# Zeros cleared outside the first stage, and TensorE kept turning the identity in four waits

**Profiler page.** The page is one execution under the profiler, slowest core; times in us unless marked ns, Lnnn a source line. Parts: engine busy times, 40 slices in busy tenths (PEclk is TensorE's granted clock), DMA queues, the critical chain, the costliest instruction groups (busy, mean ns, idle before and its releaser), DMA issues. The chain is left out here.

```text
span 632.4 us, 15168 instructions
## 1 busy us (share of the span) xinstructions
PE 564.0 (89%) x5243; PEld 432.3 (68%) x5244; DVE 391.5 (62%) x1239; ACT 363.7 (58%) x740; POOL 201.8 (32%) x389
## 2 busy tenths in 40 slices
PE   4999979888999999999999999999778599999930
PEld 2676657664776677667767766776547499999930
DVE  3699957335665576776656865767657535454524
ACT  2466536457676667657665766676343655666603
POOL 3033212002221222133232324232353335555532
PEclk9999979889999999999999999999779899999975
DMA  4589982210265246425633652450065111111132
GB/s 102 164 270 294 213 194 52 50 47 4 50 147 135 63 98 147 113 45 146 157 88 69 155 138 70 106 156 9 3 159 151 41 28 52 45 47 46 46 118 91
DMA packets 30727, 64.93 MB, mean 103 GB/s; under 512 B 5556, under 2 KB 16572, under 8 KB 30668
## 3 DMA queue, kind: packets, MB, share of 16 engines
q1 hardware_dynamic: 28244, 59.61, 37.3%
q0 software_dynamic: 2144, 4.43, 2.6%
q10 hardware_dynamic: 280, 0.11, 0.1%
HBM read 50.36 MB, written 13.78 MB: 101 GB/s over the span
## 5 line engine op out<-in xcount | busy, mean ns | idle before, releaser
L453 POOL TENSOR_TENSOR rstd<-vare,minus_half 128x1 f32<-128x1 f32 x80 | 44.1, 551 | 224.0 <-DVE vare L1402 223.0
L717 PE MATMUL ps<-ring,PT 125*64 125x128 f32 x1536 | 95.9, 279 | 0.0
L580 PE MATMUL ps<-ctxT,t 128*64 128x500 f32 x360 | 91.4, 600 | 0.5 <-ACT t L1099 0.4
L717 PEld LDWEIGHTS ps<-ring,PT 125*64 125x64 f32 x1536 | 85.0, 139 | 3.5 <-issue 1.2
L1020 PE MATMUL ps<-ctxT 128*128 128x128 f32 x560 | 70.6, 280 | 0.0
L1020 PEld LDWEIGHTS ps<-ctxT 128*128 128x128 f32 x560 | 66.8, 195 | 0.5
L705 PEld LDWEIGHTS ps<-kc,P 128*125 128x125 f32 x384 | 48.4, 197 | 22.1 <-issue 15.9
L705 PE MATMUL ps<-kc,P 128*125 128x128 f32 x384 | 57.6, 295 | 5.6 <-ACT P L1217 3.3
L1051 ACT ACTIVATE PT<-ps 125x512 f32<-125x512 f32 x64 | 37.9, 593 | 39.6 <-PE ps L705 39.6
L1276 ACT ACTIVATE ctxT<-ring 128x512 f32 x70 | 40.1, 621 | 34.7 <-PE ps L1020 31.1
L1051 ACT ACTIVATE ctxT<-ps 128x500 f32<-128x500 f32 x94 | 47.0, 614 | 6.9 <-PE ps L574 6.9
(11 more groups left out here) (302 smaller groups left out, 1100.4 us busy)
## 6 DMA issues: line engine op xcount, KB each, us to landing
ring<-in_ctx SPq DMA_DIRECT2D x16, 1344.0 KB
P<-mask_scaled SPq DMA_DIRECT2D x32, 375.0 KB, 5.7
routed<-zeros SPq DMA_DIRECT2D x4, 1950.0 KB, 13.7
ring<-in_ctx SPq DMA_DIRECT2D x16, 156.0 KB
ctxT<-routed SPq DMA_DIRECT2D x35, 65.0 KB, 1.9
wdown<-in_L_ffn_Wdown SPq DMA_DIRECT2D x4, 512.0 KB, 4.3
ring<-expert_out SPq DMA_DIRECT2D x3, 512.0 KB
t<-in_x SPq DMA_DIRECT2D x28, 28.0 KB
```

The lines of the kernel that those rows point to most:

```text
L453: nc.gpsimd.tensor_tensor(rstd[:, v:v + 1], vare[:, v:v + 1], minus_half[:], ALU.pow).then_inc(LN[k]["rs"], 1)
L580: m = nc.tensor.matmul(ps[HALF * b:HALF * (b + 1), third, 0:4 * SP], q[:, HALF * b:HALF * (b + 1)], ctxT[:, (t + 2) % RINGT, b, 4 * SP * t ...
L717: m = nc.tensor.matmul(acc[HALF * b:HALF * (b + 1), :], PT[0:SP, c, HALF * b:HALF * (b + 1)], ctx_in[t % RING][0:SP, SC * b + c, :], start ...
```

**Starting point.**

| What | Value |
|---|---|
| median of 3 runs | 629.89 us (629.77 to 633.9) |
| the profiled execution's own time | 634.35 us |
| span of the profile | 632.4 us |
| TensorE busy | 564.0 us (89%) |
| VectorE busy | 391.5 us (62%) |
| ScalarE busy | 363.7 us (58%) |
| VectorE busy, 30 to 40 us and 85 to 95 us | 9.78 us and 6.33 us of 10 |
| DMA share, 40 to 80 us and 200 to 300 us | 1.02 to 1.06, and 0.47 |
| granted TensorE clock, 450 to 455 us | 0.50 |
| granted TensorE clock, 465 to 475 us | 0.66 |
| granted TensorE clock, 500 to 505 us | 0.57 |

**Task.**

```python
x = _layernorm(x + _L0_attn_ref(x, qkv_w, qkv_b, proj_w, proj_b))      # 16 heads of 8
x = _layernorm(x + _L0_xattn_ref(x, ctx_1024, ctx_1024, mask))         # 1500 keys
x = _layernorm(x + _L0_ffn_ref(x, weight_fp8, bias, ...))              # x rounded to fp8
x = _layernorm(x + _L1_attn_ref(x, W1q, ..., ln_w, ln_b))              # scores without softmax
x = _layernorm(x + _L1_xattn_ref(x, ctx_1024, Wq, bq, Wk, bk, Wv, bv)) # 1500 keys
x = _layernorm(x + _L1_ffn_ref(x, wg, bg, Wgate, Wup, Wdown))          # top 2 of 8 experts
```

**Modification.** The four transfers that clear `routed` leave the loop that loads x in the first stage. They become eight of half the size (CLEARS = 2 * QT = 8), one behind the mask load of each of the first eight steps of the fused stage. The four context loads move up: one at every second x tile from the tenth on. The semaphore for the first weights is split in three (qkv weights, two biases, the rest), the biases are issued ahead of the projection weights, and TensorE, ScalarE and VectorE wait for the part that they use. TensorE gets `keep_busy(n)`, n transposes of the identity into PSUM whose result nobody reads: 10 ahead of the first stage, 8 in each of its first four steps, 14 and 18 in two places of the tail, and 24 ahead of the expert stage.

```diff
@@ -172,7 +172,7 @@
         pool_nudge = sb("pool_nudge", [128, U])
         hm = kc[:, K_HM:K_HM + HG]
 
-        w_k, w_a, w_c, w_dn, w_gt, w_up = sems("w", "constants a c down gate up")
+        w_k, w_q, w_b, w_a, w_c, w_dn, w_gt, w_up = sems("w", "constants qkv biases a c down gate up")
         mk_in, mk_sc, mk_out, pads, setup = sems("s", "mask_loaded mask_scaled mask_stored pads setup")
         wt_pe, wt_act, wt_dve = sems("wt", "pe act dve")
         moe_pe, moe_act, moe_dve = sems("moe_w", "pe act dve")
@@ -275,18 +275,20 @@
         gathered = [(s, 16) for s in x_ld + [mk_in]]
         rows_in = [32 * T // U + 16] * U + [32]
         qz, QZ = sem("quant"), 6
-        W_A, W_C, Z_ALL = 16 * 6, 16 * 26, 16 * (T // U + 2)
+        CLEARS = 2 * QT
+        CLEARED = U * ZERO // CLEARS
+        W_A, W_C, Z_ALL = 16 * 3, 16 * 26, 16 * (CLEARS + 2)
         STEPS = range(0, T)
 
 
         @block.sync
         def _(sp):
             nc.sync.dma_start(kc[:], consts).then_inc(w_k, 16)
-            nc.sync.dma_start(qkv_w[:], a["L0_attn_qkv_w"]).then_inc(w_a, 16)
-            nc.sync.dma_start(proj_w[:], a["L0_attn_proj_w"]).then_inc(w_a, 16)
+            nc.sync.dma_start(qkv_w[:], a["L0_attn_qkv_w"]).then_inc(w_q, 16)
             for v, n in ((a["L0_attn_qkv_b"][0:C], BQ), (a["L0_attn_qkv_b"][C:2 * C], BK)):
                 src, dst = col(v, n)
-                nc.sync.dma_start(dst, src).then_inc(w_a, 16)
+                nc.sync.dma_start(dst, src).then_inc(w_b, 16)
+            nc.sync.dma_start(proj_w[:], a["L0_attn_proj_w"]).then_inc(w_a, 16)
             for v, n in ((a["L0_attn_qkv_b"][2 * C:3 * C], R_BV), (a["L0_attn_proj_b"], R_PB)):
                 nc.sync.dma_start(rows[:, n, :], v.partition_broadcast(128)).then_inc(w_a, 16)
             sp.wait_ge(pads, 1)
@@ -345,14 +347,14 @@
                     es = slice(EX // U * n, EX // U * (n + 1))
                     nc.sync.dma_start(wdown[:, es, :, :].rearrange("p e c h -> p e (c h)"),
                                       a["L1_ffn_Wdown"][es, :, :].rearrange("e d h -> d e h")).then_inc(w_dn, 16)
-                elif n < 2 * (T // U):
-                    z = n - T // U
-                    nc.sync.dma_start(routed[ZERO * z:ZERO * (z + 1), :].rearrange("(p k r) c -> p k (r c)", p=128, r=ZR),
-                                      zeros[:].rearrange("p r c -> p (r c)").unsqueeze(1).to_broadcast([128, ZERO // 128 // ZR, ZR * (C + 2)])
-                                      ).then_inc(RS["zero"], 16)
-                else:
-                    load_ctx(n - 2 * (T // U))
-
+                elif n % 2:
+                    load_ctx((n - T // U) // 2)
+
+
+            def clear_routed(z):
+                nc.sync.dma_start(routed[CLEARED * z:CLEARED * (z + 1), :].rearrange("(p k r) c -> p k (r c)", p=128, r=ZR),
+                                  zeros[:].rearrange("p r c -> p (r c)").unsqueeze(1).to_broadcast([128, CLEARED // 128 // ZR, ZR * (C + 2)])
+                                  ).then_inc(RS["zero"], 16)
 
             rows_pad = TOP * T * (HALF - N)
             for b in range(2):
@@ -366,6 +368,8 @@
                 if i >= RING:
                     load_ctx(i)
                 load_mask(i)
+                if i < CLEARS:
+                    clear_routed(i)
             for dst, name, used, landed in ((wgate, "L1_ffn_Wgate", T - 2, w_gt), (wup, "L1_ffn_Wup", T - 1, w_up)):
                 sp.wait_ge(YS["pv"], used)
                 nc.sync.dma_start(dst.rearrange("p e c d -> p (e c) d"), a[name].rearrange("e (c p) d -> p (e c) d", p=128)
@@ -604,6 +608,11 @@
                     pe.wait_ge(XS["ctA"], 4)
                 scores(XS, tr[1][:, X0T, :], 0, third)
 
+            def keep_busy(n):
+
+                for _ in range(n):
+                    nc.tensor.transpose(ps[:, 4, 0:128], ident, ident)
+
             def step_a(r, u):
                 tick = U * r + u if isinstance(r, int) else None
                 i, j, k, l = (U * r + u - n for n in (0, 1, 3, 4))
@@ -620,7 +629,7 @@
                     xd = twice[q2].rearrange("p (b w) -> p b w", b=2)
                     pe.wait_ge(a_xT, j + 1)
                     if isinstance(j, int) and j == 0:
-                        pe.wait_ge(w_a, W_A)
+                        pe.wait_ge(w_q, 16)
                     wait(pe, a_oT, i - 4)
                     nc.tensor.matmul(ps[:, 7, 0:128], qkv_w[:, 0:C], xT, start=True, stop=True).then_inc(a_q, 1)
                     wait(pe, a_vb, j)
@@ -669,6 +678,8 @@
                             m = nc.tensor.matmul(ps[HALF * b:HALF * (b + 1), 2 + g, 0:HG * N], qT[h, HALF * b:HALF * (b + 1)],
                                                  keys[q2][h, b, :, :].rearrange("p h n -> p (h n)"), start=True, stop=True)
                     m.then_inc(a_s, 1)
+                if isinstance(r, int) and r == 0:
+                    keep_busy(8)
                 if tick == T + 3:
                     first_scores(0)
                 if live(l):
@@ -677,6 +688,8 @@
                 if live(k):
                     transposes(1)
                 if live(l):
+                    if isinstance(l, int) and l == 0:
+                        pe.wait_ge(w_a, W_A)
                     pe.wait_ge(a_oT, l + 1)
                     if live(i):
                         pe.wait_ge(a_xT, i + 1)
@@ -696,6 +709,8 @@
                     nc.tensor.transpose(ps[:, 4, 128:256], xwk_in[:], ident)
                     nc.tensor.transpose(ps[:, 4, 256:384], xwq[:], ident)
                     nc.tensor.transpose(ps[:, 4, 384:384 + EX], wg_in[:], ident[0:EX, 0:EX]).then_inc(wt_pe, 1)
+            pe.wait_ge(w_k, 16)
+            keep_busy(10)
             pipeline(pe, step_a, 4, 2)
 
 
@@ -905,6 +920,8 @@
                 m.then_inc(YS["s"] if third == 2 else YS["third"], 1)
 
             logit(T12)
+            pe.wait_ge(YS["PTd"], T13 + 1)
+            keep_busy(14)
             pe.wait_ge(CS["ao"], T14 + 1)
             pe.wait_ge(qz, QZ * (T15 + 1))
             nc.tensor.transpose(P_TR[:, 0:128], sent[1][:, T15, 0:C], ident)
@@ -949,6 +966,7 @@
             nc.tensor.transpose(P_O, on2, ident).then_inc(YS["ot"], 1)
             pe.wait_ge(YS["oT"], T13 + 1)
             nc.tensor.matmul(P_OV, oT2, xwv[:], start=True, stop=True).then_inc(YS["vm"], 1)
+            keep_busy(18)
             pe.wait_ge(YS["p"], T14 + 1)
             pe.wait_ge(YS["res"], T13 + 1)
             probabilities(0, YS, P[1], T14)
@@ -1000,6 +1018,8 @@
             counting(5)
             for n in range(EX + 8, 3 * EX):
                 moe(n)
+            pe.wait_ge(moe_act, 3 * EX)
+            keep_busy(24)
 
 
             def step_e(r, u):
@@ -1079,7 +1099,7 @@
                 if live(j):
                     act.wait_ge(a_q, j + 1)
                     if isinstance(j, int) and j == 0:
-                        act.wait_ge(w_a, W_A)
+                        act.wait_ge(w_b, 32)
                     nc.scalar.activation(t128[1][:, 6 + q2, :], ps[:, 7, 0:128], ACT.Identity,
                                          bias=cols[:, BQ:BQ + 1]).then_inc(a_qT, 1)
                 if live(p):
@@ -1290,7 +1310,7 @@
         @block.vector
         def _(dve):
 
-            dve.wait_ge(w_a, W_A)
+            dve.wait_ge(w_b, 32)
             dve.wait_ge(setup, 1)
 
             def stats(v, src, n, s_st=ln_st):
```

**Estimate beforehand.** In the first stage VectorE sets 4.94 us per tile, until x loads come late behind the zeros. Terms 7 + 2 + 2 - 1 = 10 us took 629.89 to 620 us, range 614 to 626 us.

**Outcome.** Run time went down by 1.2%.

| kernel | median, us (lowest to highest, runs) | ratio to before (95% interval) |
|---|---|---|
| before, in the runs beside the change | 631.92 (629.77 to 633.90, 7) | 1 |
| the change | 623.62 (621.21 to 627.01, 7) | 0.9878 (0.9842 to 0.9914) |

The change takes 8.3 us less by the medians, and 1.2% less by the ratio, whose interval means 5.4 to 10.0 us. The profiled execution of the changed kernel took 622.00 us (span 620.1 us), that of the kernel before 634.35 us (span 632.4 us).

A forecast was written before the change was run, and what follows sets the result against it.

The forecast's parts named there:

- the zeros: First stage, near its end: without the clears queued ahead, two or three late x tiles return 2.7 us each, about 7 us.
- the dummies at the beginning: First stage, start: dummy transposes bring TensorE's faster clock earlier, 0.8 us for each of about three tiles, less delay: 2 us.
- the clears in the fused stage: Fused stage, using about half its DMA time: eight clears of half the size cost 1 us.
- the dummies of the tail: Tail, two waits: full speed behind them is worth about 2 us each, 2 us in all after losses.
- the wait ahead of the experts: Ahead of the experts, 4.74 us: 24 dummies outlast it by about what the first block gains, so nothing.
- a wait for VectorE: Tail: part of the time won by full clock speed turns into waits for VectorE, leaving 2 us in all.
- a collision with masks and context: Fused stage: clears delay mask and context loads some 3 us in eight steps, about 644 us; slower by over 1%: 0.04.

**Why the prediction was right, and where its terms were off.**

The main cause of the measured gain is that the zeros no longer stand ahead of the x loads in the queue. The transfers moved alone made the kernel 4.1 us faster (626.05 us against 630.14, ratio 0.9935, interval 0.9910 to 0.9961), which is half of what the whole change brought (623.62 us against 631.92, ratio 0.9878). With the zeros moved and the context loads left where they were it was the same (625.70 us, ratio 0.9925). The rest came only when dummies (transposes of the identity that nobody reads) and the split semaphores were added to the moved transfers, 2.5 to 3.7 us by two runs; alone they brought nothing that can be told (628.98 us against 630.14, ratio 0.9987).

The forecast was 620 us, 10 us off 629.89: 7 for the zeros, 2 for the dummies at the beginning, 2 for those of the tail, less 1 for the clears in the fused stage. That 623.62 us lies within its 614 to 626 us is in part luck. The two largest errors had the same sign, 3 us too much for the zeros and up to 2 us for the beginning; the other two terms erred the other way, as the dummies of the tail with the split semaphores brought 0.5 to 1.7 us more than they were given and the clears cost nothing. The base moved as well: the runs of before beside the change had a median of 631.92 us.

- **The zeros: mechanism right, size off.** The prediction gave them 7 us, from x tiles 7.67 us apart instead of 4.94 us; after the change the last ones lie 5.11 us apart. The step that failed is the size, read from one trace: that execution took 634.35 us, 4.46 us over the median it stands for. From the fourth to the last scores of the first stage it took 68.52 us there, 66.41 and 65.06 us in two other traces with the zeros in place, and 61.23 to 61.99 us in all five with the zeros moved. So, against the mean of those five, the zeros cost some 7, 5 and 3.6 us in this stage, and the trace was the worst of the three. The clock is a part of it: behind the late x the granted clock was 0.73 and 0.66 (85 to 95 us), and one group of scores took 1.64 us; in the changed kernel the clock was 1.00 there and every group took 0.98 us. In the trace of before the queue of SyncE (start, length, transfer) issued x like this:

```profile
46.02 0.54 SPq L350 DMA_DIRECT2D routed<-zeros  x1
...
59.02 0.76 SPq L298 DMA_DIRECT2D t<-in_x  x2
...
64.14 0.76 SPq L298 DMA_DIRECT2D t<-in_x  x2
```

  The last zeros are issued at 46.02 us, and the x tiles issued at 59.02 and 64.14 us are turned (transposed on TensorE) at 83.02 and 90.69 us, 24 and 26.6 us later. A load of x is issued when the turn four tiles before it has freed its buffer (58.69 and 63.81 us here), so it has some 20 us at 5.1 us per tile, and only what it takes beyond that is lost. Four clears of 1,950 KB are 7.8 MB, and the DMA share was 1.02 to 1.06 from 40 to 80 us: a load of 28 KB waits for what stands before it. Two and three context loads of 1,500 KB stood between the zeros and these x loads as well, but without the zeros they did no harm: with the zeros moved and the context loads at their old places the kernel took 625.70 us. Whether the zeros alone would have made x as late is not shown.

  The Trainium skill, page "DMA: Bandwidth & Descriptors", section "Queues, rings and completion order", says that on each DMA engine the descriptors of a ring are consumed in order. The trace agrees, with its 24 to 26.6 us for x.

- **The beginning: won in the first tiles, not to be told in the total.** The prediction gave the dummies at the beginning 0.8 us for each of three tiles, less what they delay, 2 us in all. TensorE did become faster there, 0.98 us instead of 1.77 for a group of scores. But the dummies also stand ahead of the first work: the first scores start at 11.15 us in the changed kernel and at 10.11 us in the same kernel without these dummies (at 10.93 and 9.96 us in two other traces with them). The fourth scores start at 26.21 and 27.39 us, the last ones at 88.20 and 88.64 us: 1.18 us were won, and 0.44 us was left at the end of the stage; most of the rest went ahead of one turn at 62.37 us, where TensorE stood idle for 0.75 us with the dummies and 0.18 us without. Without them the changed kernel took 623.58 us, which can't be told from 623.62, so the size is the step that failed; some 1 us is neither shown nor excluded. TensorE reaches its faster pace by itself, at the second, third or fourth scores (16.80 to 28.39 us in five traces without these dummies), and from then on VectorE sets the pace, busy 4.89 of 5 us. The split of the first semaphore had no run of its own: VectorE's first operation began at 9.24 to 9.49 us in four traces without it, at 9.54 and 9.32 us in two with it, and at 8.35 and 8.36 us in two more.

  The Trainium skill, page "TensorE: Matmul & The Clock Gate", Part 1, says that the default state is throttled and that activity releases the throttle, and that the number of slow matmuls at a start varies from run to run. The traces agree: the first group of scores without dummies always took 1.77 us, and the first fast one came at 16.80 to 28.39 us, in kernels that differ in other places.

- **The tail: about the right size on top of the moved transfers, wrong length on the way.** The prediction gave the two rows of dummies 2 us, let 18 of them outlast a wait of 3.05 us, and let 24 outlast the wait ahead of the experts. The 18 last 2.13 us, 0.12 us each, and leave 1.09 us of the wait; 24 last 2.84 us and leave two idle gaps of 1.11 and 0.72 us ahead of the first expert block, whose first 16 matmuls took 3.55 us, as slow as before (3.38). Behind 14 of them the granted clock still fell to 0.57 (442 to 446 us) in the change's trace, where it had been 0.50 before (450 to 456 us). With the waits filled (21, 26 and 40 dummies) it was 1.00 behind them, but then fell to 0.60 and 0.50 from 475 to 485 us, and the whole took 622.34 us, ratio 0.9882: nothing more. Where the clock stayed up, part of the gain did turn into a wait for VectorE, as predicted: 0.86 us in the changed kernel without the first dummies. From the logit of tile 12 to the fifth expert block the five traces with dummies in the tail take 65.65 to 68.16 us and the three without 69.76 to 71.31 us, so some 3.4 us in the mean (70.70 less 67.30). In the whole they brought, with the split semaphores, 2.5 us on top of the moved transfers (626.05 to 623.58 us without the first dummies), by intervals that just overlap (0.9910 to 0.9961, and 0.9859 to 0.9929). The changed kernel with longer rows in the tail took 622.34 us, 3.7 us less than the moved transfers alone, and no run of the one lies among those of the other (621.47 to 622.87, and 624.66 to 627.44). With the zeros in place the tail's dummies brought nothing (629.89 against 629.64 us, ratio 0.9995).

  Why the same dummies pay in one setting and not in the other is not settled. In the one trace with the tail's dummies alone the experts waited 1.71 us for later gathers, which the change's trace does not show; one execution cannot say whether that is the rule.

- **The fused stage: no cost to be seen.** The prediction counted 1 us for the clears there, and named a collision with masks and context as the way to a slower kernel. From the first turn of `wdown` to the logit of tile 12 it took 333.77 us before (447.67 - 113.90) and 332.21 after (437.46 - 105.25), in the other traces 332.43 and 333.96 us with the zeros in the first stage and 330.87 to 332.46 us with the clears here. The mask loads land in 5.7 us before and after. The clears fit in between. The 1.56 us less are a matter of the clock in the first step: 12 transposes of P took 2.25 us before and 1.57 after, and 48 matmuls on the values 3.78 and 2.84.

**What to carry to other kernels.**

A small load that the next tile needs shares its queue with everything issued before it: where the DMA share stands at 1.0 and an engine waits for a 28 KB load, move the bulk that nobody needs yet into a stage whose DMA engines are half idle, and look for no gain from TensorE there. Dummy work that raises the clock can also delay what stands behind it, and another engine may set the pace: at the beginning it made the scores 1.8 times as fast, but the first of them came 1.04 us later in the change's trace than without it, and no gain of the kernel can be told. Before a term is sized from one trace, set that execution beside the median of the runs: the cost of the same zeros lay between 3.6 and 7 us in three traces.

**What the runs showed that was not expected.**

The granted clock in the records and the pace of the matmuls disagree at the start. From 15 to 20 us the kernel before shows a granted clock of 1.00 throughout:

```profile
15.00:20.00 5.00, 3.61 (x16) 2.03 (x17) 2.98 (x6) 1.84 (x4) 0.00 (x0) 1.00 0.80 195
```

Yet its scores take 1.77 us there and 0.98 us from 28 us on. The ratio of 1.8 is near the 2 of the two levels, 1.2 and 2.4 GHz, but the row alone would not show it: at the start of a kernel the length of equal matmuls is the better witness.

The same dummies and the same idle gaps do not always give the same clock. Behind the 14 dummies in the tail, the 16 matmuls on the values took 1.97 us in the change's trace:

```profile
437.71 1.73 PE L614 MATMUL ps<-kc 128*128 128x128 f32 x14
440.34 0.30 PE L927 MATMUL ps<-kc,sent 128*128 128x128 f32 x1 [0.90 <-DVE sent L1446]
...
441.82 0.46 PE L932 MATMUL ps<-wf,t 128*128 128x128 f32 x2 [0.77 <-DVE route L1633]
...
442.60 1.97 PE L732 MATMUL ps<-ring,PT 125*64 125x128 f32 x16
```

In the change without the first dummies they took 1.09 us:

```profile
438.39 1.73 PE L614 MATMUL ps<-kc 128*128 128x128 f32 x14
441.02 0.30 PE L923 MATMUL ps<-kc,sent 128*128 128x128 f32 x1 [0.91 <-DVE sent L1442]
...
442.50 0.46 PE L928 MATMUL ps<-wf,t 128*128 128x128 f32 x2 [0.77 <-DVE route L1629]
...
443.23 1.09 PE L728 MATMUL ps<-ring,PT 125*64 125x128 f32 x16
```

With 14 dummies they were slow in two traces (1.97 and 1.88 us) and fast in two (1.09 us), without dummies slow in all three (1.97 us). So one trace cannot say how many dummies hold the clock.

Nor does the clock simply stay up once the long waits are filled. With the longer rows the mean granted clock was 0.972, with the shorter ones 0.970, and what was left was a fall in a stretch (475 to 485 us) ahead of which TensorE stood idle in several short gaps of about half a microsecond:

```profile
472.17 0.66 PE L745 MATMUL ps<-kc,ring 128*128 128x128 f32 x4
473.35 0.33 PE L1006 MATMUL ps<-kc,t 128*128 128x128 f32 x1 [0.53 <-DVE t L1642]
474.04 0.49 PE L1008 MATMUL ps<-xwv,t 128*128 128x128 f32 x2 [0.37 <-ACT t L1071]
```
